# Opening of a two-layer transformer program by token halves: identity on GpSimd, 64 KB weight strips first, queries ahead of keys in three banks

**Profiler page.** One profiled execution on the slowest core, in us unless ns is written; L12 is line 12 of the kernel. 1 busy time (PEld: TensorE's weight loads), 2 busy tenths in 40 slices (PEclk: granted clock), 3 DMA queues, 4 the chain that ended last, 5 costly groups with the idle time before them and its releaser, 6 DMA issues.

```text
span 173.4 us, 3573 instructions; the slowest of 8 cores (172.7 to 173.4 us)
## 1 busy us (share of the span) xinstructions
PE 163.0 (94%) x1166; PEld 126.2 (73%) x1166; DVE 136.5 (79%) x402; ACT 100.0 (58%) x208; POOL 77.9 (45%) x100
## 2 busy tenths in 40 slices
PE   7889999999999999998999999999999999999980
PEld 6535466555655555556679988999899999999960
DVE  2334999886788788976568988889999899999983
ACT  2165587766675758788786855564536424443420
POOL 7329789999869898829100152200211830000000
PEclk9999999999999999999999999999999999999996
DMA  6699994000000000000000000000000000001001
GB/s 139 179 374 294 358 339 154 0 2 4 4 0 0 0 0 4 0 0 4 0 6 0 2 0 0 4 0 0 4 2 0 0 4 0 0 6 31 1 4 30
DMA packets 4176, 8.44 MB, mean 49 GB/s; under 512 B 807, under 2 KB 3006, under 8 KB 3774
## 3 DMA queue, kind: packets, MB, share of 16 engines
q1 hardware_dynamic: 3598, 7.75, 13.6%
q10 hardware_dynamic: 560, 0.46, 1.2%
HBM read 7.94 MB, written 0.26 MB: 47 GB/s over the span
## 4 chain that ended last, share of the span: by engine, by line
PE 77%; DVE 11%; DMA 4%; POOL 2%; issue 2%; ACT 1%; ACTq 1%; DVEq 0%
PE bank L497 10%; PE bank L509 9%; PE bank L479 9%; PE bank L721 8%; PE bank L607 5%; DMA w_q<-in_w_q 4%; PE bank L452 4%; PE bank L706 4%; PE bank L708 4%; PE bank L707 4%; PE bank L466 3%; PE bank L461 2%; DVE acc L1134 2%; PE bank L591 1%; PE bank L592 1%
## 5 line engine op out<-in xcount | busy, mean ns | idle before, releaser
L1015 DVE TENSOR_REDUCE nm<-bank 128x1 f32<-128x512 f32 x64 | 41.8, 685 | 8.7 <-PE bank L479 8.4
L820 ACT ACTIVATE probs<-bank 128x512 f32<-128x512 f32 x44 | 25.5, 598 | 10.5 <-PE bank L497 9.7
L497 PE MATMUL bank<-qx,ks 128*128 128x512 f32 x64 | 30.9, 488 | 0.4 <-ACT probs L820 0.4
L915 ACT ACTIVATE gel<-bank,vec 128x256 f32<-128x256 f32 x34 | 16.1, 475 | 24.5 <-PE bank L708 23.7
L479 PE MATMUL bank<-ks,qm 128*128 128x512 f32 x64 | 27.7, 441 | 1.5 <-POOL qm L1402 1.0
L1368 POOL TENSOR_SCALAR rstd<-mv 128x2 f32<-128x2 f32 x8 | 2.1, 268 | 39.8 <-DVE mv L997 39.8
L721 PE MATMUL bank<-fc,a 128*128 128x128 f32 x120 | 18.6, 278 | 1.0 <-DVE acc L1280 0.9
L1280 DVE SCALAR_TENSOR_TENSOR acc<-bank,comb_all,acc 128x128 f32<-128x128 f32 x60 | 18.0, 342 | 0.3 <-PE bank L721 0.2
L1262 DVE SCALAR_TENSOR_TENSOR a<-bank,vec,gel 128x256 f32<-128x256 f32 x34 | 16.3, 479 | 2.4 <-issue 1.4
L479 PEld LDWEIGHTS bank<-ks,qm 128*128 128x128 f32 x64 | 12.1, 189 | 8.0 <-issue 3.1
L497 PEld LDWEIGHTS bank<-qx,ks 128*128 128x128 f32 x64 | 12.0, 188 | 7.7 <-issue 3.1
(11 more groups left out here) (230 smaller groups left out, 384.8 us busy)
## 6 DMA issues: line engine op xcount, KB each, us to landing
w<-in_w SPq DMA_DIRECT2D x2, 1024.0 KB, 11.0
fc<-in_fc SPq DMA_DIRECT2D x1, 1920.0 KB, 15.8
fc<-in_fc SPq DMA_DIRECT2D x1, 960.0 KB, 17.8
rows<-in_rows SPq DMA_DIRECT2D x1, 512.0 KB
w_k<-in_w_k SPq DMA_DIRECT2D x1, 256.0 KB, 4.8
w_q<-in_w_q ACTq DMA_DIRECT2D x1, 256.0 KB, 7.7
w_dt<-in_w_dt SPq DMA_DIRECT2D x1, 256.0 KB, 5.3
sfc<-in_sfc SPq DMA_DIRECT2D x1, 256.0 KB, 9.4
```

The lines of the kernel that those rows point to most:

```text
L497: pe.matmul(ps_t[j % 2][:], ks[:, g, kt * P:(kt + 1) * P], qx[:, n % 2, 2 * rp:2 * rp + 2, :], start=True, stop=True).then_inc(t_made, 1)
L820: a.activation(prob(j), ps_t[j % 2][:], ACT.Exp, scale=SCALE).then_inc(exp_done, 1)
L915: a.activation(gel[:, k % RING, :], ps_g[k % RING][:, 0:SH], ACT.Gelu, bias=bias).then_inc(gelu_done, 1)
L1015: v.tensor_reduce(nm[:, n % 2, t, r:r + 1], ps_m[i % 2][:], AX, ALU.max, negate=True).then_inc(s_read, 1)
```

**Timings so far.**

| what | value |
|---|---|
| median of 3 runs | 175.4 us (175.12 to 176.32) |
| the profiled execution | 175.14 us, span of its slowest core 173.4 us |
| the spans of the 8 cores | 172.7 to 173.4 us |
| mean granted TensorE clock | 0.99 to 1.00 |
| TensorE busy | 163.0 us (94% of the span) |
| VectorE busy | 136.5 us (79%) |
| ScalarE busy | 100.0 us (58%) |
| GpSimd busy | 77.9 us (45%) |

**Reference program.**

```python
# x: [8, 512, 128], one sequence of 512 tokens per core
xn = _layernorm(x, axis=-1)
# layer 0, state-space branch
x_and_res = xn @ in_proj_w.T                      # u (256 wide) and res (128 wide)
... convolution over time, gate, scan, out_proj ...
# layer 0, attention branch (two halves of 256 tokens, 16 heads of width 8)
q, k, v = split(xn @ wi.T + bi, 3)
scores = einsum('bhqd,bhkd->bhqk', q, k) / sqrt(8)
attn = softmax(scores)                            # row maxima are subtracted first
o = einsum('bhqk,bhkd->bhqd', attn, v)
... projection, layernorm, 8 experts, layernorm ...
x = x + s * silu(ffn)
# layer 1: layernorm, linear attention, 15 experts of which 3 are taken, a shared one
```

**Patch.** The identity is made on GpSimd from the zeroed tile, and its load is dropped. Of the key and query weights only the first strip (64 KB each) is loaded at the start, the other three strips follow behind `w_in0` and `w_v`; `vec` (masks and biases) moves to ScalarE's queue. VectorE adds epsilon to the variance itself and normalizes tile by tile. The two halves are transposed into two banks, each as soon as its tile is there, with one zero product behind each pair. The first query and key strips are made by halves of 256 tokens in three banks: queries of the first half, keys of the first, keys of the second; the queries of the second half come in step 0. VectorE masks the first head of the queries itself. The first score product waits for the first half of the queries and for both halves of the keys. All tables of steps for all engines are drawn anew; `END` (270) and the number of `warm` products at the start (6) stay.

```diff
-WARM = [6, 0, 1]
+WARM = 6
-AT = {"k1": 0, "k1_hi": 1, "k1_sum": 8, "q1": 0, "q1_hi": 4, "q1_sum": 1, "k2": 4, "k2_hi": 8, "k2_sum": 7, "q2": 7,
+AT = {"k1": 0, "k1_hi": 2, "k1_sum": 0, "q1": 2, "q1_hi": 3, "q1_sum": 4, "k2": 4, "k2_hi": 5, "k2_sum": 5, "q2": 7,
...
-      44, "p_end": 48, "scan": 48, "res": 51, "res_sum": 55, "s_turn": 58, "s_tok": 60, "u0": 0, "u1": 3, "v": 0,
-      "u0_sb": 0, "u1_sb": 10, "v_sb": 1, "k1_whole": 2, "q1_whole": 5}
+      44, "p_end": 48, "scan": 48, "res": 51, "res_sum": 55, "s_turn": 58, "s_tok": 60, "u0": 0, "u1": 4, "v": 0,
+      "u0_sb": 0, "u1_sb": 9, "v_sb": 3, "k1_whole": 3, "q1_whole": 5, "q0": 0, "q0_hi": 0, "q0_sum": 1}
...
             sp.dma_start(half(x_all, 0), half(xr, 0)).then_inc(x_in[0], 16)
-            sp.dma_start(w_k[:], d["w_k"]).then_inc(w_key, 16)
-            sp.dma_start(vec[:], d["vec"]).then_inc(w_vec, 16)
+            sp.dma_start(w_q[:, 0], d["w_q"][:, 0]).then_inc(w_query, 16)
             sp.dma_start(w_in0[:], d["w_in0"]).then_inc(w_in, 16)
             sp.dma_start(w_v[:], d["w_v"]).then_inc(w_val, 16)
+            sp.dma_start(w_k[:, 1:NG], d["w_k"][:, 1:NG]).then_inc(w_key_rest, 16)
+            sp.dma_start(w_q[:, 1:NG], d["w_q"][:, 1:NG]).then_inc(w_query_rest, 16)
...
-            def warm():
+            def warm(n):
-                pe.matmul(ps_c[:, 0:SH], pad[:, 0, :], flat(pad), start=True, stop=True)
+                pe.matmul(ps_c[:, 0:n], pad[:, 0, :], flat(pad)[:, 0:n], start=True, stop=True)
...
+            def first(ps, w, h):
+                return pe.matmul(ps[:, 0:SH], w[:, 0, :], xT[:, SH * h:SH * (h + 1)], start=True, stop=True)
...
-                pe.wait_ge(qm_made, H1 + n if n else r + 1)
+                if i == 0:
+                    pe.wait_ge(first_qm, 1)
+                elif n or r:
+                    pe.wait_ge(qm_made, H1 - 1 + n if n else r)
...
-            for i in range(WARM[0]):
-                warm()
-            pe.wait_ge(w_ident, 16)
-            for h in range(H):
-                pe.wait_ge(pre[h].sem, pre[h].after("xn"))
-                pe.wait_ge(ga.read, ga.start(f"xT_{h}"))
-                turn(ps_a, flat(half(xn, h)), TH).then_inc(ga.made, 1)
-                for i in range(WARM[h + 1]):
-                    warm()
+            for i in range(WARM):
+                warm(SH)
+            pe.wait_ge(consts.sem, consts.after("ident"))
+            for h, ps in ((0, ps_a), (1, ps_b)):
+                for t in range(TH):
+                    pe.wait_ge(pre[h].sem, pre[h].after("xn" if t else "xn_first"))
+                    mm = pe.transpose(ps[:, t * P:(t + 1) * P], xn[:, TH * h + t], ident[:])
+                mm.then_inc(gb.made if h else ga.made, 1)
+                warm(P if h else SH)
+            pe.wait_ge(ga.read, ga.full("xT_0"))
+            pe.wait_ge(w_query, 16)
+            first(ps_m[0], w_q, 0).then_inc(first_made, 1)
             pe.wait_ge(w_key, 16)
-            pe.wait_ge(ga.read, ga.full("xT_1"))
-            stack(ps_a, ga, "k0", w_k, 0)
-            pe.wait_ge(w_query, 16)
-            stack(ps_b, gb, "q0", w_q, 0)
+            first(ps_a, w_k, 0).then_inc(ga.made, 1)
+            pe.wait_ge(gb.read, gb.full("xT_1"))
+            first(ps_m[1], w_k, 1).then_inc(first_made, 1)
             for s in range(END):
+                if s == AT["q0"]:
+                    first(ps_b, w_q, 1).then_inc(gb.made, 1)
...
-            act.dma_start(ident[:], d["ident"]).then_inc(w_ident, 16)
-            act.dma_start(w_q[:], d["w_q"]).then_inc(w_query, 16)
+            act.dma_start(w_k[:, 0], d["w_k"][:, 0]).then_inc(w_key, 16)
+            act.dma_start(vec[:], d["vec"]).then_inc(w_vec, 16)
...
-            stack(ga, "k0", ps_a, 0, ks, 0, col("bk", 0))
-            stack(gb, "q0", ps_b, 1, qs, 0, col("bq", 0))
+            dve.wait_ge(first_hi, 1)
+            first(qs, "bq", ps_m[0], 1, 0).then_inc(first_read, 1)
+            dve.wait_ge(first_read, 1)
+            v.tensor_scalar(qm[:, 0, 0, :], qs[:, 0, 0:SH].bitcast(F32), wide("strip1", H1)[:, 0:1], None, ALU.mult).then_inc(first_qm, 1)
+            dve.wait_ge(first_hi, 2)
+            first(ks, "bk", ps_a, 0, 0).then_inc(ga.read, 1)
+            dve.wait_ge(first_hi, 3)
+            first(ks, "bk", ps_m[1], 0, 1).then_inc(first_read, 1)
...
             p.memset(pad[:], 0.0).then_inc(consts.sem, 1)
+            pool.wait_ge(consts.sem, consts.after("pad"))
+            p.affine_select(ident[:], pad[:, 0, :], pattern=[[-1, P]], compare_op=ALU.not_equal, fill=1.0, base=0,
+                            channel_multiplier=1).then_inc(consts.sem, 1)
```

More of the change, by code:

```diff
@@ L64 @@
[L64 to L72, removed]
-RELU_ON_VECTOR = [0, 1]
-PARTS_HI = [86, 89, 98, 102, 104, 105, 116, 117, 127]
-PARTS_LO = [78, 80, 81, 90, 91, 98, 102, 127, 132]
-TAIL_AT = [{"stats2": 139, "z2": 142, "gain": 142, "tanh": 141, "w": 145, "ws": 150, "stats3": 150, "xn1": 151,
[3 rows of a table removed]
@@ L80 @@
[L80 to L85, removed]
+SHIFT = [9, 19, 27, 32, 42, 50, 57, 67]
@@ new lines @@
+SHIFTED = [11, 20, 28, 32, 42, 50, 57, 64]
+WEIGHTED = [[22, 22, 23, 25], [32, 32, 32, 32], [38, 40, 42, 42], [46, 46, 50, 50], [55, 55, 58, 58], [60, 64, 66,
+            66], [70, 71, 74, 74], [81, 88, 88, 88]]
+OUTPUT = [27, 32, 43, 49, 58, 68, 74, 102]
+TURN = [30, 40, 46, 51, 61, 70, 80, 93]
+WRITTEN = [31, 40, 46, 51, 63, 73, 79, 92]
+AT = {"k1": 0, "k1_hi": 2, "k1_sum": 0, "q1": 2, "q1_hi": 3, "q1_sum": 4, "k2": 4, "k2_hi": 5, "k2_sum": 5, "q2": 7,
[3 rows of a table added]
+      44, "p_end": 48, "scan": 48, "res": 51, "res_sum": 55, "s_turn": 58, "s_tok": 60, "u0": 0, "u1": 4, "v": 0,
+      "u0_sb": 0, "u1_sb": 9, "v_sb": 3, "k1_whole": 3, "q1_whole": 5, "q0": 0, "q0_hi": 0, "q0_sum": 1}
@@ new lines @@
+POST_AT = [{"onT": 53, "on_sb": 53, "proj": 57, "r1": 58, "z": 62, "turn2": 64, "x1": 64, "logits": 66, "group": 67,
+           "gexp": 69, "expert": 70, "eexp": 72, "comb": 70, "cturn": 77, "cT": 77, "bias": 92, "bias_add": 84,
+           "x1_lo": 63}, {"onT": 100, "on_sb": 107, "proj": 109, "r1": 103, "z": 125, "turn2": 127, "x1": 130,
+           "logits": 138, "group": 137, "gexp": 134, "expert": 139, "eexp": 135, "comb": 143, "cturn": 144, "cT": 148,
+           "bias": 152, "bias_add": 168, "x1_lo": 136}]
@@ new lines @@
+UP = [[68, 72, 77, 91, 95, 106, 117, 126], [139, 140, 141, 144, 149, 153, 165, 176]]
+HIDDEN = [[68, 71, 80, 104, 108, 112, 118, 128], [134, 137, 146, 159, 160, 164, 166, 167]]
+DOWN = [[76, 88, 93, 102, 109, 121, 132, 134], [140, 142, 149, 154, 165, 174, 177, 180]]
+SUM = [[76, 81, 92, 99, 104, 128, 134, 136], [146, 153, 160, 161, 167, 171, 181, 185]]
+RELU_ON_VECTOR = [0, 1]
+PARTS_HI = [66, 79, 96, 102, 105, 106, 110, 113, 125]
+PARTS_LO = [78, 79, 82, 85, 96, 101, 117, 133, 135]
+TAIL_AT = [{"stats2": 137, "z2": 139, "gain": 141, "tanh": 143, "w": 144, "ws": 148, "stats3": 149, "xn1": 156,
[3 rows of a table added]
@@ new lines @@
+GATE1_AT = [{"lsum": 167, "score": 167, "top8": 170, "rep": 171, "mask": 177, "tsum": 184, "comb": 187, "cturn1": 189,
+            "cT1": 190, "bias1": 195, "bias1_sb": 205}, {"lsum": 217, "score": 218, "top8": 221, "rep": 224, "mask":
+            224, "tsum": 225, "comb": 226, "cturn1": 229, "cT1": 229, "bias1": 236, "bias1_sb": 236}]
+LIN_AT = [{"q": 177, "q_sb": 175, "kv": 191, "kv_sb": 192}, {"q": 205, "q_sb": 203, "kv": 207, "kv_sb": 208}]
+LIN2_AT = [{"vk": 210, "vk_sb": 210, "num": 213, "on": 213, "oT": 216, "oT_sb": 215, "pr": 222, "s1": 223}, {"vk":
+           254, "vk_sb": 202, "num": 216, "on": 216, "oT": 221, "oT_sb": 222, "pr": 227, "s1": 234}]
@@ L90 @@
 BIAS1 = 10
-FIN_AT = [{"tanh": 225, "gate": 235}, {"tanh": 256, "gate": 263}]
+FIN_AT = [{"tanh": 228, "gate": 237}, {"tanh": 257, "gate": 260}]
 END = 270
-FILL = [7, 19, 16, 9, 12, 8, 18, 14, 13, 20]
-W1_HI = [44, 49, 54, 58]
-POOL_AT = {"shared_hi": 24, "heads0": 0, "rest_k1": 4, "rest_q1": 4, "heads1": 4, "pieces0": 6, "heads2": 6, "conv0":
+FILL = [6, 12, 8, 8, 13, 18, 11, 13, 6, 19]
+W1_HI = [44, 48, 53, 56]
+POOL_AT = {"shared_hi": 34, "heads0": 0, "rest_k1": 1, "rest_q1": 1, "heads1": 3, "pieces0": 4, "heads2": 5, "conv0":
            6, "shifted0": 7, "conv1": 7, "pieces1": 8, "conv2": 7, "heads3": 9, "conv3": 8, "shifted1": 10, "pieces2":
[5 rows of a table removed]
[5 rows of a table added]
 POOL_END = 43
@@ L127, in after @@
         return self.at[name] + 1
-GA_USES = ["xT_0", "xT_1", "k0", "k1", "k2", "k3", "z0", "z1", "p", "res", "s_turn",
+GA_USES = ["xT_0", "k0", "k1", "k2", "k3", "z0", "z1", "p", "res", "s_turn",
            "turn4_0", "logits1_0", "turn4_1", "logits1_1"]
-GB_USES = ["q0", "q1", "q2", "q3",
+GB_USES = ["xT_1", "q0", "q1", "q2", "q3",
            "onT_0", "proj_0", "turn2_0", "logits_0", "cturn_0", "bias_0", "onT_1", "proj_1", "turn2_1", "logits_1", "cturn_1",
@@ L156 @@
 ROWS = ["ln1_g", "ln1_b", "ln2_g", "ln2_b", "gate_b", "bo", "bp", "sb"]
-PRE = ["stats", "moments", "eps", "rstd", "xn"]
```

(82 more changed lines are left out.)

**After the run.** New time over old: 0.991, so faster.

The changed kernel took 173.84 us (median of 5, 173.64 to 180.82) beside 175.18 us for the kernel before (median of 5, 175.07 to 176.32). The ratio is 0.991, with a 95% interval of 0.9881 to 0.994: 1.3 us by the medians, 1.6 us by the ratio. Ratios leave out disturbed executions, in which cores stay at a granted clock of 0.81 for much of the time or to the end; experiment 3 has no other kind, and is told by its profile.

What follows compares the result with a forecast made beforehand. The prediction took TensorE to bound the kernel behind the opening. Its summed work put the first score 2.1 us earlier, at about 11.3; 175.4 minus 2.1 is 173.3 us. It predicted 173.2 us, range 171.5 to 175.1.

Steps and rivals of the forecast that it cites:

- TensorE is the limit behind the opening, so savings come through to the end: Between 25 and 35 us TensorE is busy 9.91 of 10 us; what the opening saves there reaches the end, not more.
- Zero products hold TensorE to about 6.2 to 6.5 us, identity from GpSimd or not: At the start, zero products run from 1.09 for 5.42 us, so transposes can't begin before about 6.2 to 6.5.
- TensorE's own work, summed, puts the first score at about 11.3 us, 2.1 us earlier: Opening: transposes and zeros to 7.6, half products to 9.5, state-space product 1.02 and values 1.05; first score before at 13.40.
- Both waits, 0.97 us for query weights and 1.04 us for the mask, go away: Before the first score: 64 KB strips there when transposes end; three short VectorE steps replace the wait for GpSimd's mask.
- The new tables may add or take half a microsecond: Behind the opening, the order drawn anew may add or take half a microsecond; nothing expected on the mean.
- The strongest way to no gain was late weights or stalls from the new tables: State-space weights or late key strips land after TensorE asks, or new tables add stalls; 2.5 us lost, time 175.8 us.
- 173.2 us, a gain of 2.2: Whole kernel: predicted time 173.2 us, range 171.5 to 175.1, from 175.4 us before.
- within 1%: Whole kernel: time within 1% of before, chance 0.34; faster by over 1% had 0.60, slower by over 1% 0.06.

Runs made afterwards that it cites:

- experiment 3: The changed kernel without the two zero products behind the pairs of transposes; all 7 executions took 191.05 to 191.53 us (median 191.12).

**Why the prediction was right, and what it left out.**

**The main cause.** The change is faster because TensorE reaches the first score product 2.2 us earlier on the slowest core, and all that follows is a rigid block behind it: 157.5 to 157.6 us from that product, the first of queries and keys, to the last VectorE step on every core before, and 157.3 to 157.6 us after on cores at full clock. With the new opening and the old tables of steps the ratio was 0.9862 (0.9792 to 0.9932); with the old opening and the new tables it was 1.0001. When 2.1 us of zero products were put into the new opening, the time rose by 2.2 us (174.0 to 176.18).

**What took part of it back.** TensorE's granted clock fell to 0.81 of full speed some 5 to 9 us behind the first score, for 8 to 15 us, on four to eight cores of the changed kernel. Such cores ended 158.0 to 159.2 us behind their first score. In the profiled execution the slowest core's first score went from 13.50 to 11.31 us (-2.2) and its distance to the end from 157.6 to 158.6 (+1.0), which leaves -1.2 us; cores 4 to 7, at full clock throughout, gained 2.5 us. With zero products holding the first score where it was before the change, the new kernel was 0.7 us slower than the old one by the medians (176.18 - 175.5), and 0.4 us by the ratio (1.0023, 0.9995 to 1.005).

Point by point:

- *TensorE is the limit behind the opening, so savings come through to the end.* Right that they come through, by the rigid distance above. That nothing else would count goes too far, as the granted clock changed. And TensorE is not the limit alone: on cores held at 0.81 to the end the distance was 175.9 to 176.2 us, 12% more than at full clock, where 1 / 0.81 would make it 23% (an estimate).
- *Zero products hold TensorE to about 6.2 to 6.5 us, identity from GpSimd or not.* Right for this execution: the identity was ready at 1.57 us (1.28 + 0.29), and the transposes began at 6.1 to 6.4, on the mean of the cores as before (6.3). In a second profile of the changed kernel they began at 5.5 to 6.2, and four cores had waited 0.2 to 0.5 us for the normalized tokens, so there the zeros weren't what held them.
- *TensorE's own work, summed, puts the first score at about 11.3 us, 2.1 us earlier.* The forecast is right and the sum is not: 10.8 to 11.3, with no wait in front of it. The terms as written (9.5 + 1.02 + 1.05) give 11.6. Products overlap, so that the last two took 11.31 - 9.64 = 1.7 us from start to start, and the four half products 9.64 - 7.92 = 1.7 in place of 1.9, while they began at 7.92 and not at 7.6. On the slowest core these errors cancel, which is luck; the other cores were 0.2 to 0.5 us ahead. The keys were ready at 10.96 and not by 10.3, 0.35 us before they were needed.
- *Both waits, 0.97 us for query weights and 1.04 us for the mask, go away.* Right that they go; the size of the first was misread. The 0.97 us are idle time of the weight load, which overlaps products. The timeline of core 1 before shows the key product until 9.34 and the query product from 9.48:

```profile
8.24 1.10 PE L466 MATMUL bank<-xT,w_k 128*128 128x512 f32 x2
...
9.48 1.13 PE L466 MATMUL bank<-xT,w_q 128*128 128x512 f32 x2
```

From the first product to the first score it was 5.16 us on this core, 4.74 or 4.75 on three cores and 5.57 on the slowest, so these weights cost 0 to 0.8 us. The means over the cores tell where the 2.2 us come from (13.21 to 10.96). From the start of the value products to the first score it was 2.1 us and is 0.8 (the mask). From the first transpose to the first product it was 1.9 and is 1.3, a part that the prediction had in its sum and in none of its two waits. From there to the state-space product it was 2.1 and is 1.7 (the weights, for the most part). With the loads as before the first score came at 10.9 us on one core and at 12.9 on another, which waited 1.89 us for `w_in0`. So the small strips pay on the unlucky cores, and these set the time; over the executions the gain is unclear, with a ratio of 0.9941 (0.989 to 0.9991) beside 0.991 (0.9881 to 0.994) with the strips.
- *The new tables may add or take half a microsecond.* Right: nothing that shows in the time behind the old opening, and about 0.4 us less from first score to end behind the new one.
- *The strongest way to no gain was late weights or stalls from the new tables.* This is the step that failed: neither occurred, and what took back up to 1 us, the granted clock, was no term of the sum. The profile before showed 1.00 throughout this stretch, and the prediction carried that over without a word.
- *173.2 us, a gain of 2.2.* 173.84 was measured, a gain of 1.3 by the medians, and the ratio of 0.991 lies in the branch "within 1%", which had been given 0.34 against 0.60 for more. The fall cost the slowest core 1.0 us; without it the profiled execution of 174.11 us would be at about 173.1 (an estimate).

**What makes the clock fall** is open. It goes with the new opening: with the old opening and the new tables no pair of cores fell in 10 executions. But the short fall was seen only with the new opening and the new tables together. With the new opening and the old tables the clock held in three of five executions, and in two it fell to the end. A wait of 0.7 us ahead of the first score product, put back in, did not keep it up: four cores fell in each of 5 executions, and the time was 0.2 us longer (174.08 to 174.6 and 173.86 to 174.14). The Trainium skill, "TensorE: Matmul & The Clock Gate", "Seeing it yourself" in Part 1, describes a limiter that takes a whole die to 13/16 of the clock once a third core on it runs dense products, and holds it while the load lasts. The level agrees with the trace (0.81). The rest does not: in one profile cores 2 and 3 fell while cores 0 and 1 of the same die stayed at 1.00, and core 2's clock came back while TensorE went on without a gap (busy for 26.00 of the next 26 us). Why without the zero products two or three pairs of cores stayed at 0.81 to the end (191.1 us) is open too: that kernel was not run on a second chip, and the changed one not on that chip. There, cores stayed low in 16 of 23 executions of kernels with the new opening (some with the zeros in place), and in 1 of 29 with the old one.

**What to carry to other kernels.**

Where the busiest engine works without idle time behind the opening, measure the distance from its first real product to the end, core by core: if it is the same everywhere, the opening is worth its full length, and a plain sum of that engine's own work, from start to start of its products and not by their overlapping durations, predicts it to some tenths. When an opening is made shorter on all cores, look at the granted clock of every core behind it before counting the gain: here the fall took back 1.0 us of 2.2. Look also at how many executions fall to the end, which the median of the undisturbed ones hides. Judge loads in the opening by the slowest core: with the large loads one core waited 1.9 us where its neighbour waited for nothing.

**What was not expected of the hardware.**

- A granted clock of 0.81, lifted again after 8 to 15 us with TensorE as busy as before, and in some executions not lifted to the end. Then it cost about 18.5 us: 175.9 to 176.2 us from the first score product to the last VectorE step, beside 157.4 to 157.5 on two cores at full clock in the same execution, without the zero products between the transposes.
- It strikes neighbouring pairs of cores (0 and 1, 2 and 3, 4 and 5, 6 and 7), and not always the die.
- A stretch of 15 us at 0.81 cost one core 1.3 us (158.7 from the first score to the end, 157.4 on a core of the same die at full clock), where the share of the clock alone (0.19 of 15 us) would be 2.9 us. The core at full clock had its TensorE idle for 0.68 of these 15 us and VectorE busy for 13.71, the other 0.46 and 12.54. That VectorE takes part in the limit would fit this, and was not tested.
